# Expert weights as split halves, made in the mixer stage and streamed through two slots; up product in three single passes

### What does this kernel compute?

```python
scores = x @ Wr.T + br                      # N = 8 experts, K = 2 of them per token
w = softmax(scores); idx = top_k(scores + biases_N, 2)
val = w[idx] / sum(w[idx])
h = einsum('md,ndh->nmh', x, Wl1) + bl1     # D = 256, 2H = 1024
a, b = h[..., :H], h[..., H:]               # H = 512
y = einsum('nmh,nhd->nmd', silu(a) * b, Wl2) + bl2
out = sum over the token's two experts of val * y

x = u
x = x + mixer(layernorm(x)); x = x + ffn(layernorm(x))
x = x + attention(layernorm(x)); x = x + ffn(layernorm(x))
```

### Which lines change?

The mixer makes the split halves of W1 and W2 in 12 units (one each in chunks 3 to 14): a raw load, a rounding copy on ScalarE, a subtraction on GpSimd, and stores of both halves to memory (`w_split`). The expert stages load one expert's halves (128 x 6144 words) at a time into one of two slots of SBUF, the next but one when an expert's last tile is done. The up product is made of three single passes, so the tokens are split too (a new VectorE operation for each tile). The transposes of the tile after next move ahead of the second half of the up product. The mixer no longer keeps all of `u` in SBUF but loads each chunk of it again for the residual sum. Every expert gets at least one tile.

```diff
+        EW = 2 * (KD * 2 * HF + KF * D)
+        w_split = nc.dram_tensor("w_split", [E, P, EW], f32, kind="Internal").ap()
+        UNITS = E + E // 2
+        RING = rounded("RING", "W1", 0, 2 * EW).rearrange("p (s n) -> p s n", s=2)
...
-        def round_w2(act, f):
-            act.wait_ge(loaded_w2[f], 16)
-            for i in range(4):
-                act.activation(W2HI[:, w2_part(i)], W2[:, w2_part(i)], ACT.Copy).then_inc(R[f]["w2_hi"], 1)
-
-        def rest_w2(dve, f):
-            for i in range(4):
-                dve.wait_ge(R[f]["w2_hi"], i + 1)
-                dve.tensor_tensor(W2LO[:, w2_part(i)], W2[:, w2_part(i)], W2HI[:, w2_part(i)].bitcast(f32), ALU.subtract)
...
+        def ring_load(sp, n):
+
+            sp.dma_start(RING[:, n % 2].bitcast(f32), w_split[n % E]).then_inc(ring_loaded[n % 2], 16)
+
+        def ring_rest(sp, f):
+
+            for e in range(2, E):
+                sp.wait_ge(R[f]["y"], sp.value_load(ENDS[0:1, e - 2:e - 1], min_val=1, max_val=SLOTS_T))
+                ring_load(sp, f * E + e)
+                ring_here(sp, f * E + e)
...
 pe_up:
+                    eng.wait_ge(weights_here, expert(p) + (E * f + 1))
                     eng.wait_ge(r["xt"], t + 1)
                 need(eng, r["hb" if n else "ha"], t - 1)
                 for k in range(KD):
-                    i = eng.matmul(BK[2 * p + n][:, :], XTF[:, p, k, :],
-                                   W1v[:, ds(e, 1), k, n * HF:(n + 1) * HF], start=k == 0, stop=k == KD - 1)
+                    x, at = slice(k * P, (k + 1) * P), k * 2 * HF + n * HF
+                    i = split_matmul(eng, BK[2 * p + n][:, :], XFH[:, p, x], XFL[:, p, x],
+                                     RING[:, ds(s, 1), at:at + HF], RING[:, ds(s, 1), KD * 2 * HF + at:KD * 2 * HF + at + HF],
+                                     k == 0, k == KD - 1)
...
+            def dve_xt(t, p):
+                need(eng, r["up1"], t - 1)
+                eng.wait_ge(r["xth"], t + 1)
+                eng.tensor_tensor(XFL[:, p], BK[4][:, 0:D], XFH[:, p].bitcast(f32), ALU.subtract).then_inc(r["xt"], 1)
...
                         pe_hidden(t, p)
+                        if there(t + 2):
+                            pe_transpose(t + 2, h + 1, p)
                         if there(t + 1):
                             pe_up(t + 1, o, 1)
-                        if there(t + 2):
-                            pe_transpose(t + 2, h + 1, p)
                         pe_down(t, p)
...
 mixer, ScalarE:
+            def split_high(c, h):
+                if not isinstance(c, int) or 0 <= c - 3 < UNITS:
+                    need(act, split_stored[h], 32 * (c - 3))
+                    act.wait_ge(raw_loaded[h], 16 * (c - 2))
+                    act.activation(RAWHI[:, h], RAW[:, h], ACT.Copy).then_inc(M["w_hi"], 1)
 mixer, GpSimd:
+            def split_low(c, h):
+                pool.wait_ge(M["w_hi"], 2 * c + (h - 5))
+                for i in range(2):
+                    x = slice(i * 512, (i + 1) * 512)
+                    ins = pool.tensor_tensor(RAWLO[:, h, x], RAW[:, h, x], RAWHI[:, h, x].bitcast(f32), ALU.subtract)
+                ins.then_inc(M["w_lo"], 1)
 mixer, VectorE:
+                    dve.wait_ge(M["x_here"], 16 * c)
...
+            def store_split(n, h):
+                sp.wait_ge(M["w_lo"], 2 * n + h + 1)
+                e, at, lo = (n, h * HALF, 2 * HALF) if n < E else (2 * (n - E) + h, 4 * HALF, HALF)
+                for w, to in ((RAWHI, at), (RAWLO, at + lo)):
+                    sp.dma_start(w_split[e][:, to:to + HALF], w[:, h].bitcast(f32)).then_inc(split_stored[h], 16)
...
+    c[:, C_K128] = -1
```

More of the change, by code:

```diff
@@ L76, in hybrid_block @@
         W1 = sb("W1", E * KD * 2 * HF)
-        W1v = W1[:, :].rearrange("p (e k n) -> p e k n", e=E, k=KD)
         CST = sb("CST", C_N)
@@ L87, in hybrid_block @@
         IDC = sb("IDC", 4, i32)
+        ENDS = sb("ENDS", E, i32)
         PHASE = sb("PHASE", 18848)
@@ L149, in hybrid_block @@
         dve_step, act_step, pool_step, pe_step = sem("dve_step"), sem("act_step"), sem("pool_step"), sem("pe_step")
-        loaded_small, loaded_w1, loaded_b = sem("loaded_small"), sem("loaded_w1"), sem("loaded_b")
-        loaded_w2 = [sem(f"loaded_w2_{f}") for f in range(2)]
+        loaded_small, loaded_b = sem("loaded_small"), sem("loaded_b")
+        ring_loaded, weights_here = [sem(f"ring_loaded{s}") for s in range(2)], sem("weights_here")
+        raw_loaded, split_stored = ([sem(f"{n}{h}") for h in range(2)] for n in ("raw_loaded", "split_stored"))
         loaded_x = [sem(f"loaded_x{b}") for b in range(2)]
@@ L201, in hybrid_block @@
         XNT1 = STATS[:, 32:32 + P]
+        XRES = X[:, 0:2 * D].rearrange("p (b d) -> p b d", b=2)
+        HALF = 1024
+        RAW = X[:, 2 * D:2 * D + 2 * HALF].rearrange("p (h n) -> p h n", h=2)
+        RAWLO, RAWHI = (rounded(n, "X", 2 * D + i * 2 * HALF, 2 * HALF).rearrange("p (h n) -> p h n", h=2)
+                        for i, n in enumerate(("SPLIT_LO", "SPLIT_HI")))
+        LOGITS0 = X[:, 2 * D + 4 * HALF:2 * D + 4 * HALF + NQ * E]
+        UNITS = E + E // 2
         LN4, LNP4, LNT4 = (STATS[:, 4 * i:4 * i + 4] for i in range(3))
@@ L207, in hybrid_block @@
         XT0 = XDT
[L210 to L217, removed]
+        RING = rounded("RING", "W1", 0, 2 * EW).rearrange("p (s n) -> p s n", s=2)
+        B2 = W1[:, 2 * EW:2 * EW + E * D].rearrange("p (e n) -> p e n", e=E)
+        assert 2 * EW + E * D <= (E - 1) * KD * 2 * HF
         B1 = X[:, 0:E * 2 * HF].rearrange("p (e n) -> p e n", e=E)
@@ L223, in hybrid_block @@
         YO = ftake(2 * D).rearrange("p (b n) -> p b n", b=2)
-        XTF = ftake(2 * D).rearrange("p (b k t) -> p b k t", b=2, k=KD)
         HA, HB = (ftake(2 * HF).rearrange("p (b n) -> p b n", b=2) for _ in range(2))
@@ L227, in hybrid_block @@
                     for i, n in enumerate(("HIDDEN_HI", "HIDDEN_LO")))
+        ftake(4 * HF)
+        XFH, XFL = (rounded(n, "KEEP", ftake.at[0] + 2 * i * D, 2 * D).rearrange("p (b n) -> p b n", b=2)
+                    for i, n in enumerate(("TOKENS_HI", "TOKENS_LO")))
+        ftake(4 * D)
         def split_matmul(pe, out, hi, lo, w_hi, w_lo, start, stop):
@@ L372, in hybrid_block @@
             "xtr", "xs", "xdt", "xdec", "dx", "square", "ln", "sum", "xn", "xn_tr", "xn_t", "logits", "logits_out",
-            "sum_stored", "rows_stored")}
+            "sum_stored", "rows_stored", "x_here", "w_hi", "w_lo")}
         ROUTE = {n: sem(f"route_{n}") for n in (
             "exp_in", "exp_out", "routed", "summed", "onehot", "listed", "idx", "weighed", "weights_stored", "gate",
-            "tr", "xt", "up0", "up1", "ha", "silu", "hb", "gated", "htr", "ht", "y", "yo", "w2_hi", "hth")}
+            "tr", "xt", "xth", "up0", "up1", "ha", "silu", "hb", "gated", "htr", "ht", "y", "yo", "hth")}
         R = [{**ROUTE, **{n: sem(f"{n}_{f}") for n in ("gath0", "gath1", "scat0", "scat1")}} for f in range(2)]
@@ L519, in route_dve @@
                 st.after()
+            st(dve.tensor_copy(ENDS[:, :], g["END"]))
             dve.tensor_copy(EXPERT[:, :], g["EF"]).then_inc(r["routed"], 1)
@@ L531, in route_dve, with ring_here @@
             st.clear()
-        def w2_part(i):
-            return slice(i * 2048, (i + 1) * 2048)
-        def round_w2(act, f):
-            act.wait_ge(loaded_w2[f], 16)
-            for i in range(4):
-                act.activation(W2HI[:, w2_part(i)], W2[:, w2_part(i)], ACT.Copy).then_inc(R[f]["w2_hi"], 1)
-        def rest_w2(dve, f):
-            for i in range(4):
-                dve.wait_ge(R[f]["w2_hi"], i + 1)
-                dve.tensor_tensor(W2LO[:, w2_part(i)], W2[:, w2_part(i)], W2HI[:, w2_part(i)].bitcast(f32), ALU.subtract)
[L546 to L551, removed]
+        def ring_load(sp, n):
+            sp.dma_start(RING[:, n % 2].bitcast(f32), w_split[n % E]).then_inc(ring_loaded[n % 2], 16)
+        def ring_here(sp, n):
+            sp.wait_ge(ring_loaded[n % 2], 16 * (n // 2 + 1))
+            sp.sem_inc(weights_here, 1)
+        def ring_rest(sp, f):
[3 more added lines that the diff above has]
+                ring_here(sp, f * E + e)
         def load_b2(eng):
@@ L560, in route_sp @@
         def route_sp(sp, f):
-            sp.wait_ge((A if f else M)["sum_stored"], 16 * NC)
+            if f:
+                sp.wait_ge(A["sum_stored"], 16 * NC)
+            else:
+                sp.wait_ge(R[f]["exp_in"], 1)
             sp.dma_start(B1, b1.unsqueeze(0).broadcast_to([P, E, 2 * HF])).then_inc(loaded_b, 16)
@@ L594, in experts @@
                 under_way = [eng.alloc_register(f"{eng_name}_expert{p}_{f}") for p in range(2)]
+                slot_of = [eng.alloc_register(f"{eng_name}_slot{p}_{f}") for p in range(2)]
             def fetch_expert(t):
@@ L599, in take_expert, with slot @@
             def take_expert(p):
-                eng.reg_mov(under_way[p], coming)
+                if eng_name == "pe":
```

(134 more changed lines are left out.)

### What does the profiler show before the change?

How to read it: one execution, slowest core, us unless ns; L and a number is a source line. 1 busy time by engine, 2 the same in 40 slices (tenths; PEclk the granted TensorE clock), 3 DMA queues, 4 the chain that set the end, 5 groups by cost and what they waited for, 6 DMA issues and landing times. The chain is left out here.

```text
span 1890.2 us, 33640 instructions
## 1 busy us (share of the span) xinstructions
PE 1673.1 (89%) x9112; PEld 1259.1 (67%) x9113; DVE 1289.4 (68%) x2938; ACT 795.8 (42%) x1620; POOL 679.8 (36%) x788
## 2 busy tenths in 40 slices
PE   3789999999944999999993799999984799999997
PEld 3678878887733666666662688888873466666664
DVE  6368988888867666666664477777768566666664
ACT  2378888888731222222221444444431222222221
POOL 2223333233300555555552421211210355555554
PEclk9999999999955999999997899999995899999999
DMA  4000101010055232322325001100016123233232
GB/s 147 1 1 7 45 23 33 22 44 22 11 167 195 43 50 46 47 48 45 51 45 158 27 29 39 39 22 22 22 34 231 35 45 48 48 47 49 45 50 35
DMA packets 80312, 100.06 MB, mean 53 GB/s; under 512 B 18160, under 2 KB 71664, under 8 KB 79760
## 3 DMA queue, kind: packets, MB, share of 16 engines
q0 software_dynamic: 27408, 38.22, 12.7%
q1 hardware_dynamic: 49968, 56.11, 8.9%
q10 hardware_dynamic: 2896, 5.24, 0.8%
HBM read 63.50 MB, written 36.05 MB: 53 GB/s over the span
## 5 line engine op out<-in xcount | busy, mean ns | idle before, releaser
L642 PE MATMUL BK<-W,KEEP 128*128 x1136 | 545.8, 604 | 2.4 <-ACT KEEP L668 2.4
L642 PEld LDWEIGHTS BK<-W,KEEP 128*128 128x128 f32 x1136 | 195.9, 192 | 152.8 <-issue 146.9
L677 ACT ACTIVATE HIDDEN_HI<-BK 128x512 fp32r<-128x512 f32 x142 | 84.8, 597 | 469.1 <-PE BK L652 469.1
L234 PE MATMUL BK<-W_HI,HIDDEN_HI 128*128 x568 | 171.9, 303 | 3.3 <-DVE HIDDEN_LO L742 3.3
L609 POOL COPY IDC<-IDX 128x1 int32 (+1 forms) x142 | 104.0, 732 | 168.3 <-SPq L146 149.2
L236 PE MATMUL BK<-W_HI,HIDDEN_LO 128*128 x568 | 159.8, 281 | 0.0
L235 PE MATMUL BK<-W_LO,HIDDEN_HI 128*128 x568 | 159.4, 281 | 0.0
L611 POOL DMA_INDIRECT KEEP<-xn_dram,IDC x142 | 143.3, 1009 | 41.1 <-POOL IDC L609 41.1
L684 DVE COPY GATE<-KEEP 128x1 f32 x142 | 21.8, 154 | 191.7 <-PE BK L642 191.7
L975 DVE SCALAR_TENSOR_TENSOR PHASE<-PHASE 128x256 f32<-128x256 f32 x288 | 124.9, 500 | 38.0 <-ACT PHASE L1331 38.0
L693 DVE TENSOR_TENSOR KEEP<-BK,X 128x512 f32<-128x512 f32 x142 | 98.3, 692 | 70.1 <-PE BK L642 70.1
(11 more groups left out here) (296 smaller groups left out, 4396.3 us busy)
## 6 DMA issues: line engine op xcount, KB each, us to landing
W<-in_w SPq DMA_DIRECT2D x9, 1024.0 KB, 11.0
PHASE<-in_w SPq DMA_DIRECT2D x2, 4096.0 KB, 14.7
X<-in_b SPq DMA_DIRECT2D x2, 4096.0 KB, 24.1
X<-in_u SPq DMA_DIRECT2D x2, 2048.0 KB, 12.4
acc_dram<-X SPq DMA_DIRECT2D x16, 256.0 KB, 2.5
xn_dram<-W SPq DMA_DIRECT2D x16, 256.0 KB, 2.2
X<-acc_dram SPq DMA_DIRECT2D x16, 256.0 KB, 5.8
out<-X SPq DMA_DIRECT2D x16, 256.0 KB, 2.1
```

Of the source, the lines that this page charges most:

```text
L234: pe.matmul(out, hi, w_hi, start=start, stop=False)
L642: i = eng.matmul(BK[2 * p + n][:, :], XTF[:, p, k, :], W1v[:, ds(e, 1), k, n * HF:(n + 1) * HF], start=k == 0, stop=k == KD - 1)
L677: eng.activation(HTH[:, p], BK[5][:, :], ACT.Copy).then_inc(r["hth"], 1)
```

### What were the times without the change?

| what | value |
|---|---|
| time, median of 3 (lowest to highest) | 1887.5 us (1886.56 to 1888.83) |
| the profiled execution's own time, its span | 1891.96 us, 1890.2 us |
| TensorE (PE) / VectorE (DVE) / ScalarE (ACT) / GpSimd (POOL) busy | 89% / 68% / 42% / 36% |
| mean granted TensorE clock | 0.945 |
| tiles in the two expert stages together | 142 |
| EXPERT list written, then first gather issued, first router stage | 591.81 us, 602.21 us |
| ScalarE, copy of 128x2048 to a rounded high half | 1897 ns |
| GpSimd, tensor operation on 128x512 | 1072 ns |
| scattering DMA of one tile, issue to landing | 3.8 us |

### What happened to the run time?

Run time went up by 2.0%.

The changed kernel takes 1926.4 us (median of 4 runs, 1922.8 to 1929.7) against 1887.9 us before (median of 4). The ratio is 1.0204, with a 95% interval of 1.0182 to 1.0227. It is slower by 39 us, where 93 us less were forecast. The profiled execution has a span of 1922.4 us against 1890.2, so the traces account for 32.2 us of it.

The account below looks back on a forecast made before the run. The prediction took TensorE to bound the expert stages, with a gather loop close behind. It summed 1887.5 - 89 (expert stages) - 18 (routers) + 14 (mixer) to about 1795 us, range 1758 to 1845.

Parts of the forecast that it names:

- With slot loads of 3.1 MB beside the gathers I expect 5.0 us on average: Expert stages: with the loads, 5.0 us a tile on average, 0.63 us saved on 142 tiles, 89 us less.
- the restart of a gather: Expert stages: 3.0 us to a gather's issue, 2.9 to landing, estimated 3.7 behind it; two tiles take about 9.6 us.
- The quiet pace: Expert stages: TensorE's own bound falls to about 4.9 us a tile, and the gather loop comes close at 4.8.
- Twelve passes at 0.23 us: Up product in the expert stages: twelve single passes, 2.75 us a tile in place of near 3.4.
- The mixer: Mixer: twelve units add ScalarE (about 2 us) and GpSimd (4.3 us) work each, costing 1.2 us per unit, 14 us.
- The routers: Router stages: losing the split of W2 between expert list and first gather saves 9 us each, 18 in all.
- The rival named for a slower kernel: Mixer pays 74 us, late gathers and loads leave 50 us gain, router 10: about 1902 us; slower by over 0.2%: 0.13.

### Why was the prediction wrong?

**The main cause of the slowdown is the twelve loads of expert weights inside the expert stages.** Each brings 3.1 MB in one DMA that lands after 10.5 us, and a gather or scatter issued meanwhile waits for most of it: up to 7.7 us for a gather in place of 2.8. With the twelve loads left out the kernel took 1865.3 us, 61 us less than the changed kernel's 1926.4 and 1.2% less than the 1887.8 before. With the same bytes in eight pieces, each issued when the one before had landed, it took 1890.1. With the eight pieces issued at once it took 1918.2. So the bytes themselves are the smaller part; the burst in the DMA queues is the larger. The loss has two forms: of 60.7 us in the two stages, 41 are TensorE standing idle, and 20 are the same work done more slowly: behind the first of these stalls its granted clock was at the lower level (0.50 of full speed, 1.2 GHz), and over the stages it was 0.96 and 0.95 on average in place of 0.99. The prediction had no term for the clock.

**The step that failed was "With slot loads of 3.1 MB beside the gathers I expect 5.0 us on average".** It put 0.1 to 0.2 us per tile, 14 to 28 us in all, on the loads. They cost 61, 0.43 a tile. The prediction had itself found that the restart of a gather (3.0 us to its issue, 2.9 to its landing) takes 5.9 us, more than a tile's time, so it had the reason in hand: at the first load of the stage a gather was issued at 675.98 and the transposes could have run near 679.7, which leaves 0.8 us beyond the normal 2.9. A load of 10.5 us could not hide there. The prediction gave no reason for its 0.1 to 0.2 us; the load had to be priced as latency on a loop with 0.8 us of slack.

**The quiet pace was mis-sized too.** The forecast was 4.8 to 4.9 us a tile for a stage that no load disturbs; without the loads it is 5.48, so without loads the stages gave 22 us (819.8 to 797.7) and not over 100. Three parts make up the 5.48, as read from the traces:

- The up product. Twelve passes at 0.23 us are 2.8 us, as forecast. Each half also loses some 0.1 us at its start, so the two halves take 2.98 us where the float32 product took 3.44 (two halves of 1.72 each). TensorE's own work per tile is about 5.06 us and not 4.9.
- The down product now waits. Behind the transposes of the hidden rows come ScalarE's copy, VectorE's subtraction and 0.26 us until TensorE starts, 1.84 us in all. Before, the second half of the up product and two transposes covered this with 1.85 us of TensorE's work. The cheaper up product covers only 1.62. So 0.2 us a tile of the saving turned into a wait (0.19 on average without loads). The sum had no such term. No run took that wait away; it stayed at 0.19 us when the register work did not.
- TensorE's register work. The slot is found by a maximum and a modulo, and the weights by a wait against a register, at the head of each tile. Ahead of the up product TensorE stands about 0.4 us in every second tile and hardly at all in the others, 0.24 us on average. With the loads left out and the register work of the kernel before, the kernel took 1840.8 us, 24.5 us less than with the loads alone left out: 0.17 us per tile over 142 tiles, most of the gap. The forecast had no such term. The three sum to 5.06 + 0.19 + 0.24, the 5.49 us of a quiet tile.

**Right were the smaller terms.** The mixer was to pay 14 us and paid 13.9; a chunk took 28.3 us where it took 27.0, 1.4 us per unit against 1.2. The close agreement is in part luck, as its parts differ from the estimate: GpSimd's subtraction on 128x512 took 1501 ns and not 1072, six microseconds per unit and not 4.3, and VectorE was busy 29 us longer, which no term foresaw. No run tells which of them paced the mixer. The routers were to give 18 us and gave 16.5. Attention gave 3.8 us that was not forecast; why is open. The rival named for a slower kernel put most of the loss on the mixer (74 us), which did not happen; its other half, late gathers and slot loads that eat the gain, did, and harder than it said.

The sum in the order of the traces is 1890.2 + 13.9 - 16.5 - 3.8 - 22.1 + 60.7 = 1922.4 us, the span of the changed kernel's profiled execution.

### What carries over to other kernels?

Before a large prefetch is put beside small DMAs that a loop waits for, take the slack of that loop from the trace (here 0.8 us) and compare it with the landing time of the prefetch (10.5 us); the mean bandwidth says nothing about it. Count what follows a stall too: here TensorE lost another 1.5 us to its clock behind 3.75 us of standing. If the prefetch has to be there, issue it in pieces with a wait between them (36 us less here), and check that the chain still ends in time for the shortest stretch that it has to hide behind. When an engine's work per tile shrinks, list what it was covering: the other engines' chain and its own register work come to light by as much as the cover shrinks.

### What did the runs show of the hardware?

The order of service was not expected. With each load of expert weights cut into eight pieces that were issued at once, a gather was held almost as long as by the single transfer (largest landing 7.2 us in one stage and 7.8 in the other, against 7.7), though a piece is 384 KB and not 3072. The Trainium skill ("DMA: Bandwidth & Descriptors", section "Queues, rings and completion order") says that a DMA engine takes turns between the queues that have work, packet by packet. If such turns were all that a gather waits for, smaller packets should have let it through sooner. The pieces came in 1152 packets where the single load's 3.15 MB came in 144, and the kernel took 1918.2 us in place of 1926.4, against 1890.1 with a wait between the pieces. So these runs do not show such turns at work for a gather that GpSimd issues behind such a load, and why is open.

VectorE slowed in the mixer. Groups of instructions by line (count, busy us, mean ns): the mixer's most frequent VectorE operation and one GpSimd operation before, then the same two after with the new GpSimd operation.

```profile
L975 DVE SCALAR_TENSOR_TENSOR PHASE<-PHASE 128x256 f32<-128x256 f32 x278 | 121.0, 500 | 29.7 <-ACT PHASE L1331 29.7
L1652 POOL TENSOR_TENSOR PHASE<-PHASE 128x512 f32<-128x512 f32 x32 | 42.8, 1338 | 0.0
```
```profile
L1042 DVE SCALAR_TENSOR_TENSOR PHASE<-PHASE 128x256 f32<-128x256 f32 x276 | 133.5, 546 | 21.0 <-ACT PHASE L1398 21.0
L1725 POOL TENSOR_TENSOR PHASE<-PHASE 128x512 f32<-128x512 f32 x32 | 36.9, 1153 | 0.0
L1732 POOL TENSOR_TENSOR SPLIT_LO<-X,SPLIT_HI 128x512 fp32r<-128x512 f32 x48 | 70.6, 1501 | 0.0
```

The VectorE operation rose from 500 to 546 ns; 46 ns on 276 of them are 12.7 us of its time, beside 70.6 us of new GpSimd work. The Trainium skill ("SBUF — State Buffer", section "SBUF: two separate sides") says that among the engines only VectorE and GpSimd share a pair of ports into SBUF and can hold each other up there. The slower VectorE agrees with it. GpSimd's side is mixed: one of its operations on 128x512 rose from 1072 to 1267 ns, but the one shown fell from 1338 to 1153. No run here took GpSimd's new work away, so the cause is not shown.
